# First scores of a block: two steps left empty at the block border, two pairs inside

## The edit

The units of blocks 0 and 1 stay. From block 2 on, a block's units keep their order and their last step, but they leave the first two steps of the block's sixteen empty (steps 16 j - 22 and 16 j - 21). Each later unit up to unit 7 stands two steps later than before, units 7 and 8 stand in one step (the tenth), and so do units 10 and 11 (the twelfth); from unit 11 on the places are the old ones. TensorE's first scores and VectorE's maxima move alike. No work, buffer or wait is added or removed.

```diff
+FIRST_STEPS = (2, 3, 4, 5, 6, 7, 8, 9, 9, 10, 11, 11, 12, 13, 14, 15)
+
+
+def first_at(n):
+
+    out = [n + AHEAD] if 0 <= n + AHEAD < 2 * H else []
+    j, d = (n + AHEAD) // H, (n + AHEAD) % H
+    if 2 <= j < NJ:
+        out = [H * j + i for i in range(H) if FIRST_STEPS[i] == d]
+    return [(unit // H, unit % H) for unit in out]
...
-                if 0 <= n + AHEAD < MOE0:
-                    first_scores((n + AHEAD) // H, (n + AHEAD) % H)
+                for j, i in first_at(n):
+                    first_scores(j, i)
...
-                if 0 <= n + AHEAD < MOE0:
-                    maxima((n + AHEAD) // H, (n + AHEAD) % H)
+                for j, i in first_at(n):
+                    maxima(j, i)
```

## The computation

```python
x = ln(x + local_attention(x))       # 16 heads of 8, band: |q - k| <= 64
x = ln(x + cross_attention(x, ctx))  # 16 heads of 8, rotary, no mask
x = ln(x + moe(x) + shared(x))       # 16 experts (top 2, sigmoid gates), 128 wide, and a shared FFN 256 wide
```

## The kernel as it stood

| What | Value |
|---|---|
| median of 3 runs | 262.63 us |
| profiled execution, its own time | 263.76 us |
| its span in the trace | 262.0 us |
| mean granted TensorE clock | 0.967 of full speed |
| TensorE busy | 234.3 us (89%) |
| VectorE busy | 205.4 us (78%) |
| ScalarE busy | 150.1 us (57%) |
| L826 maxima, x128 | 75.8 us, mean 620 ns |
| L535 products of the first scores, x256 | 47.1 us, mean 266 ns |
| L529 band of the local first scores, x64 | 21.6 us, mean 337 ns |

### Profiler output for the unedited kernel

The page is one execution under the profiler, slowest core; times in us unless marked ns, Lnnn a source line. Parts: engine busy times, 40 slices in busy tenths (PEclk is TensorE's granted clock), DMA queues, the critical chain, the costliest instruction groups (busy, mean ns, idle before and its releaser), DMA issues.

```text
span 262.0 us, 6038 instructions
## 1 busy us (share of the span) xinstructions
PE 234.3 (89%) x2015; PEld 177.2 (68%) x2015; DVE 205.4 (78%) x533; ACT 150.1 (57%) x358; POOL 132.7 (51%) x220
## 2 busy tenths in 40 slices
PE   3797798999997998988998999999999999999991
PEld 1443555776674575754565557788879999899990
DVE  5868655678678688897799887886769979999982
ACT  2311165665674475765667557777575588477660
POOL 4518045345545465475648104354334756597791
PEclk9999799999999899997999799999999999999997
DMA  6377286350446443455250074422213333349600
GB/s 200 103 205 190 69 220 205 85 135 4 114 129 265 90 137 112 111 154 140 75 167 8 6 134 73 88 64 81 70 40 74 98 113 66 85 106 150 124 12 20
DMA packets 23607, 28.33 MB, mean 108 GB/s; under 512 B 2728, under 2 KB 20328, under 8 KB 22728
## 3 DMA queue, kind: packets, MB, share of 16 engines
q1 hardware_dynamic: 21784, 26.57, 39.9%
q10 hardware_dynamic: 1792, 1.38, 1.9%
HBM read 24.01 MB, written 3.74 MB: 106 GB/s over the span
## 4 chain that ended last, share of the span: by engine, by line
PE 56%; DVE 19%; DMA 7%; issue 7%; POOL 5%; ACT 3%; SPq 1%; POOLq 0%; ACTq 0%; DVEq 0%
PE ps_o L576 10%; PE ps_s L713 9%; PE ps_s L535 8%; DVE row_max L826 7%; PE ps_t L556 6%; PE ps_a L638 4%; POOL h_full L1267 4%; PE ps_s L529 3%; PE ps_a L742 3%; PE ps_e L661 3%; DMA q_stack<-scratch_parts 3%; DVE k_stack L957 2%; PE ps_t L713 2%; DMA scratch_parts<-probs 2%; PE ps_o L742 2%
## 5 line engine op out<-in xcount | busy, mean ns | idle before, releaser
L826 DVE TENSOR_REDUCE row_max<-ps_s 128x2 f32<-128x384 f32 (+1 forms) x128 | 75.8, 620 | 21.8 <-PE ps_s L535 18.9
L1014 ACT ACTIVATE probs<-ps_t 128x384 f32<-128x384 f32 (+1 forms) x128 | 67.6, 543 | 36.6 <-PE ps_t L556 36.1
L535 PE MATMUL ps_s<-k_stack,q_stack 72*128 72x192 bf16 (+1 forms) x256 | 47.1, 266 | 4.7 <-DVE row_max L826 3.8
L556 PE MATMUL ps_t<-q_stack,k_stack 75*128 75x192 bf16 (+1 forms) x256 | 46.4, 262 | 0.0
L1267 POOL TENSOR_TENSOR h_full<-q_stack,k_stack 128x256 f32<-128x256 f32 x35 | 29.6, 861 | 18.0 <-DVE q_stack L950 12.1
L535 PEld LDWEIGHTS ps_s<-k_stack,q_stack 72*128 72x128 bf16 x256 | 22.3, 100 | 21.6 <-DVE row_max L826 7.6
L576 PE MATMUL ps_o<-probs,v_ones 128*32 128x192 f32 (+1 forms) x512 | 32.4, 373 | 1.1 <-ACT probs L1014 1.1
L1256 POOL TENSOR_SCALAR_AFFINE_SELECT probs<-probs 128x128 f32<-128x128 f32 (+1 forms) x64 | 20.2, 350 | 25.8 <-ACT probs L1014 25.8
L1267 POOL TENSOR_TENSOR h_full<-q_stack 128x256 f32<-128x256 f32 x29 | 24.0, 838 | 17.5 <-DVE q_stack L950 9.1
L713 PE MATMUL ps_s<-y2T_hi,w_gu_hi 128*128 128x256 f32 x94 | 29.0, 309 | 1.1 <-issue 0.6
L556 PEld LDWEIGHTS ps_t<-q_stack,k_stack 75*128 75x128 bf16 x256 | 24.3, 99 | 6.6
(11 more groups left out here) (164 smaller groups left out, 517.0 us busy)
## 6 DMA issues: line engine op xcount, KB each, us to landing
k_stack<-scratch_w SPq DMA_DIRECT2D x35, 128.0 KB, 3.1
k_stack<-scratch_parts SPq DMA_DIRECT2D x21, 192.0 KB
q_stack<-scratch_w SPq DMA_DIRECT2D x29, 128.0 KB, 2.9
q_stack<-scratch_parts SPq DMA_DIRECT2D x8, 288.0 KB
w_gu<-w_gu_dram SPq DMA_DIRECT2D x9, 256.0 KB, 5.5
q_stack<-scratch_parts SPq DMA_DIRECT2D x3, 576.0 KB
scratch_parts<-k_parts SPq DMA_DIRECT2D x21, 64.0 KB
scratch_parts<-q_parts SPq DMA_DIRECT2D x6, 192.0 KB, 2.5
```

The lines of the kernel that those rows point to most:

```text
L535: last = pe.matmul(dst[:, k * width:(k + 1) * width], q_stack[j % NS][0:KS_ROWS, h, qt * P:(qt + 1) * P], k_stack[j % NS][0:KS_ROWS, h, k0 ...
L556: last = pe.matmul(dst[:, kt * width:(kt + 1) * width], k_stack[j % NS][0:KT_ROWS, h, kt * P:(kt + 1) * P], q_stack[j % NS][0:KT_ROWS, h, ...
L826: dve.tensor_reduce(row_max[j % 2][:, qt, 2 * pair:2 * pair + 2], ps_s[unit % 2][:, 0:2 * width].rearrange("p (k w) -> p k w", k=2), AX.X, ...
L1014: act.activation(probs[:, unit % PT_RING, 0:width], ps_t[unit % 2][:, 0:width], ACT.Exp, scale=SCALE).then_inc(exp_done, 1)
```

## A guess before measuring

VectorE at borders and TensorE inside blocks were taken as limits. Per block 0.65 + 0.6 - 0.4 - 0.45 = 0.4 us gained, about 2 us over five to six blocks: 260.6 us, range 257.4 to 263.2.

## Timing with the edit

Change in run time: +2.3%.

The change makes the kernel slower: 270.27 us median of 4 runs (269.05 to 271.29) against 263.95 us for the kernel before beside them (262.62 to 266.49), a ratio of 1.0226 with a 95% interval of 1.0122 to 1.033. It is slower beyond the noise; whether by more than 2% the interval leaves open. The profiled execution took 269.05 us with a span of 267.3; it is the fastest of the four and has the highest mean granted clock (0.980, the others 0.955 to 0.967). The change adds twelve lines, so that line 535 of before is line 547 here.

The account below looks back on a forecast made before the run.

Parts of the forecast that it names:

- VectorE is the limit at a block's border and TensorE inside the block: Between about 57 and 152 us: VectorE busy 7.61 of 8.20 us at the border, TensorE 11.24 of 11.40 inside.
- the 6.9 us that TensorE waits for VectorE: Most that better placing can return without a clock change: 3.8 us for maxima, 1.6 negated maxima, 1.5 layer norm.
- The layer norm ends 0.65 us earlier without the two maxima: At a block's border: the first skipped maximum (0.68 us) leaves the chain whole, the second (0.69) frees almost nothing.
- 0.6 us of waits for maxima per border that go too: Behind the layer norm: most of TensorE's waits for maxima, 3.8 us over six blocks, go, about 0.6 us each.
- The pairs fit into the 3.7 us that VectorE has free inside a block: Inside a block: two maxima (1.3 us) fit; costs are 0.4 us later negated maxima and 0.4 to 0.5 of TensorE work.
- The strongest way to the other side: Pairs find bank or VectorE busy, negated maxima come 1.3 us later, their 1.6 us wait grows: 264.5 us; no own chance.
- The low clock that shorter waits might spare: After the border, granted clock 0.88, about 1.4 of 11.4 us: sparing it in every block would give some 257 us.

## Review

### Why the prediction was wrong

The prediction was 260.6 us, 2 us faster; the kernel took 270.27 us, 2.26% slower than before, outside the range and on the other side. The main cause is the pairs. The two freed steps at a block's border are paid for with two steps inside it that issue two units, and first scores have only two PSUM banks, two buffers filled in turn. Unit n + 2 may not begin until VectorE has taken the maximum of unit n. With one unit per step TensorE has two steps of other work in that time; around a pair it has one. TensorE in a cross block of the kernel after (L547 the first scores, x4 is a pair, L568 the second scores), and VectorE below it:

```profile
114.44 0.60 PE L673 MATMUL ps_e<-ident,oT 128*128 128x128 f32 x4
114.87 0.68 PE L547 MATMUL ps_s<-k_stack,q_stack 72*128 72x256 bf16 x4
115.39 0.38 PE L568 MATMUL ps_t<-q_stack,k_stack 75*128 75x256 bf16 x2
116.31 0.39 PE L547 MATMUL ps_s<-k_stack,q_stack 72*128 72x256 bf16 x2 [0.54 <-DVE row_max L838]
```

```profile
115.37 0.29 DVE L888 TENSOR_TENSOR o_tok<-ps_e,denom 128x128 f32<-128x128 f32 x1
115.58 1.87 DVE L838 TENSOR_REDUCE row_max<-ps_s 128x2 f32<-128x512 f32 x3
```

TensorE begins the pair at 114.87, VectorE is still at the normalisation, its maxima begin at 115.58, and the unit after the pair begins at 116.31, when the first of them is done. Between its start and that of the second scores ahead of it lie 0.92 us, where the old order has 0.22; 0.70 us are lost. In a local block, with VectorE free, it is 0.48 instead of 0.17. The old order in the same steps, from a second trace of it, has no such pause:

```profile
112.70 0.38 PE L547 MATMUL ps_s<-k_stack,q_stack 72*128 72x256 bf16 x2
112.92 0.38 PE L568 MATMUL ps_t<-q_stack,k_stack 75*128 75x256 bf16 x2
113.14 0.38 PE L547 MATMUL ps_s<-k_stack,q_stack 72*128 72x256 bf16 x2
113.36 0.38 PE L568 MATMUL ps_t<-q_stack,k_stack 75*128 75x256 bf16 x2
```

These are the steps in which TensorE was the limit, so each pause is time. In blocks 2 to 6, from 46.77 to 140.46 us, the kernel lost 3.60 us against that trace of the old order at equal clock. With the pairs moved to the ninth and eleventh steps of a block, and nothing else, 1.85 of them came back; with the pairs left where the change has them and the border filled again (the sixth and seventh steps empty in its place), none did. Added up over all pairs of these blocks, from the starts in the two traces, the pauses come to an estimated 3.8 us, which is the loss. With the pairs moved the same count gives 1.8 us (0.31 us in block 2, none in block 3, 0.4 to 0.6 in each of blocks 4 to 6), about the 1.75 us by which that kernel still lies over the old order. By this count the pairs account for the loss in blocks 2 to 6, and the emptied border is left with next to nothing. That the moved pairs cost by their pauses is read from the trace; no run sets it apart.

The points of the prediction, one by one:

- **VectorE is the limit at a block's border and TensorE inside the block, and better placing can return at most the 6.9 us that TensorE waits for VectorE**: the turn of the limits was read rightly. At equal clock the border shown took 7.04 us instead of 8.04, and the inside, to which the two units moved, 11.58 instead of 10.20. But not all of the 6.9 us could be had at a border: of the 3.8 us of waits for maxima, 1.2 stood behind the router's gates in block 7.
- **The layer norm ends 0.65 us earlier without the two maxima**: right. The chain from the negated maxima to the normalised rows took 0.60 us less, and its second maximum had indeed stood in the shadow of GpSimd's rstd: VectorE's wait for that rose from 0.23 to 0.82 us.
- **0.6 us of waits for maxima per border that go too**: this step failed for the most part. The waits for maxima at borders did fall, from 2.6 to 0.6 us in all, but TensorE waited at the next thing instead: for the layer norm 3.1 instead of 1.5 us, of which 0.94 are the layer norm of block 4 told below. Together the sum had 1.25 us for the border of each block. What the emptied border is worth alone no run shows: the two kernels with the border filled and the sixth and seventh steps empty were 0.76 and 0.36 us longer over blocks 2 to 6 than their counterparts with the border empty, but each has 1.1 us of waits for ScalarE's exponentials there, where the counterparts have 0.2.
- **The pairs fit into the 3.7 us that VectorE has free inside a block, so that they cost TensorE only the work of two units (0.45 us) and 0.4 us of lateness at the negated maxima**: this is the step that decided. The work was sized rightly: the four matmuls of two units of a cross block take 0.44 us by their starts. But free time over a stretch is no measure for a loop through two banks. What counts is the way from a unit's products over its maximum to the next product but one, against TensorE's other work in between. In blocks 2 to 6 that cost 0.3 us at three of the four pairs of the local blocks, about 0.7 behind the second pair of each cross block and up to 0.3 at the first, none of it in the sum.
- **The strongest way to the other side** was named rightly (the pairs find their bank or VectorE busy) but priced at 264.5 us through later negated maxima. Those waits hardly moved (1.9 us, with 1.6 and 2.0 in two traces of the old order). The time went at the pairs themselves.
- **Block 7 was not looked at.** Its first scores share VectorE with the router of block 4. With the change there alone the kernel took 268.03 us, 1.73% over before; with the change in blocks 2 to 6 alone 266.15, 0.72%. At equal clock block 7 lost 2.87 us between the two traces. TensorE there, after the unit that already waited for the router's work in the old order:

```profile
148.77 0.39 PE L547 MATMUL ps_s<-k_stack,q_stack 72*128 72x256 bf16 x2 [1.27 <-DVE row_max L838]
...
150.32 0.39 PE L547 MATMUL ps_s<-k_stack,q_stack 72*128 72x256 bf16 x2
151.64 0.38 PE L547 MATMUL ps_s<-k_stack,q_stack 72*128 72x256 bf16 x2 [0.93 <-DVE row_max L838]
...
153.18 0.66 PE L673 MATMUL ps_e<-ident,oT 128*128 128x128 f32 x4 [0.28 <-ACT wT L1111]
153.67 0.60 PE L547 MATMUL ps_s<-k_stack,q_stack 72*128 72x256 bf16 x4
...
155.11 0.39 PE L547 MATMUL ps_s<-k_stack,q_stack 72*128 72x256 bf16 x2 [0.61 <-DVE row_max L838]
```

The wait of 1.27 us is old (1.20 in the old order). New are 0.93 inside the first pair (the second unit waits for a maximum behind the router's gates), 0.61 behind the second pair and 0.28 between them: 1.82 us. With 0.94 us for the layer norm of block 4, told below, which goes back to the emptied border (the two kernels with that border full do not have this wait), that is 2.76 of the 2.87. This split is read from the trace; no run took the pairs of block 7 apart from its emptied border at equal clock.

- **The low clock that shorter waits might spare**: the traces point both ways. Blocks 2 to 6 had 0 to 3.4 us of it with moved units and 3.4 to 6.8 with the old order; one such 3.4 us cost 1.4 us there (91.49 against 90.09 in two traces of the old order). But in block 7 the traces of three of the five kernels with units moved there had 10.2 us of it, all behind a wait for a maximum of 1.1 to 2.2 us. That is part of why those three came out at 268.14 to 271.16 us; how much of it, no run shows.

Open stays when the clock falls behind a wait: the old order had 1.2 us of wait in the same place with 3.4 us of low clock in one trace and none in the other.

### What to carry to other kernels

Before putting two units of a double-buffered chain into one step, walk the loop: from the producer's end through the consumer to the buffer's release, against the producer's other work until it needs that buffer again. Free time of the consumer, added up over a stretch, says nothing about it: here 3.7 us were free and a pair still cost up to 0.7 us. And a wait that is taken away at one place is a gain only as far as the next wait behind it does not grow: here 2.0 us went at the maxima and 1.6 came back at the layer norm. A step that is emptied anywhere takes away what filled another wait, as the 1.1 us for ScalarE's exponentials show in the kernels with the sixth and seventh steps empty.

### What the runs showed of the hardware that was not expected

A VectorE instruction took almost four times as long beside one of GpSimd. In block 7 of the kernel after, the layer norm's two instructions (L908) took 1.54 us together, with 0.60 in the old order. The operations on VectorE and GpSimd that bear on it:

```profile
142.11 0.62 POOL L1252 TENSOR_SCALAR w_gu_hi<-w_gu 128x512 fp32r<-128x512 f32 x1
142.62 1.54 DVE L908 TENSOR_SCALAR ctxT<-z,mean_var,rstd 128x128 f32<-128x128 f32 x2
142.81 1.27 POOL L1255 TENSOR_TENSOR w_gu_lo<-w_gu,w_gu_hi 128x512 fp32r<-128x512 f32 x1
```

The same instruction over the whole kernel (min, median and max in ns):

```profile
L908 DVE TENSOR_SCALAR ctxT<-z,mean_var,rstd x8: 335/340/1289, 142.6 to 215.0; 128x128 f32<-128x128 f32 x8
```

One of the two took 1.29 us where the median is 0.34, and it ended at 144.16, just behind GpSimd's subtraction (142.81 + 1.27 = 144.08). The Trainium skill, page "SBUF — State Buffer", section "SBUF: two separate sides", says that VectorE and GpSimd share a pair of SBUF ports, which one instruction can hold for its whole length while the other waits. The trace agrees in the main: the held-up instruction ends with the subtraction, though 0.08 us behind it is less than the 0.34 us that a run begun only then would take. The traces of the two other kernels that empty block 7's border have the same (1.29 and 1.30 us at most), and the ones with that border full have at most 0.77. That GpSimd is the cause is read from these overlaps; no run moved the subtraction. In the old order the layer norm began before the subtraction; the change put it behind unit 0's maximum, which in turn waited 0.66 us for TensorE.

The idle time that the trace states ahead of a matmul is less than the pause: the 0.92 us between two starts at a pair are listed as 0.54, as the matmuls ahead are shown with a tail of 0.38 us that otherwise overlaps the next. Some pauses of 0.3 us are not listed in the waits at all, and the waits add up to less than the time lost: TensorE's idle time in blocks 2 to 6 grew by 0.9 us (from 6.7 to 7.6), the stretch by 3.60.
